# A fused two-layer graph kernel on eight cores: 512 unread bytes in DRAM behind each partition's run of adjacency cells

### What is the reference?

```python
def layer0(h, adj, weight, bias):          # h = relu(layernorm(x))
    a = adj + eye(4096)
    d = rsqrt(sum(a, axis=1))
    return (d[:, None] * a * d[None, :]) @ (h @ weight) + bias

def layer1(h, adj, W, B):                  # h = relu(layernorm(x))
    msg = h @ W + B
    sens = exp(-(1.0 / adj - 1.0) ** 2 / 0.5)
    return where(adj < 1.0, sens, 0.0) @ msg

x = x + layer0(relu(layernorm(x)), adj, ...)   # x: 4096 x 128 f32
x = x + layer1(relu(layernorm(x)), adj, ...)   # adj: 4096 x 4096 f32
```

### What does the change do?

The DRAM tensor `adj_cells` is laid out anew. Behind each partition's run of a load stand 128 f32 (512 bytes) that no transfer reads. For loads of four cells the start of a run is then 8.5 KB behind the start of the one before it, where it was 8 KB; for loads of one cell it is 2.5 KB where it was 2 KB. The host fills the gaps with zeros. What is read, the number and order of the transfers, their sizes, slots, semaphores and waits stay as they are, and so does the layout in SBUF. `adj_own` and the tokens keep their layout.

```diff
+ROW_GAP = P
...
     loads, work, slot_of, free_after, last_load = place()
-    firsts = list(accumulate([len(x.cells) for x in loads], initial=0))
-    adj_d = nc.dram_tensor("adj_cells", [firsts[-1] * P * CELL], f32, kind="ExternalInput").ap()
+    firsts = list(accumulate([P * (len(x.cells) * CELL + ROW_GAP) for x in loads], initial=0))
+    adj_d = nc.dram_tensor("adj_cells", [firsts[-1]], f32, kind="ExternalInput").ap()
...
-                src = adj_d[firsts[turn] * P * CELL:firsts[turn + 1] * P * CELL].rearrange("(p c e) -> p c e", p=P, e=CELL)
+                src = adj_d[firsts[turn]:firsts[turn + 1]].rearrange("(p r) -> p r", p=P)[:, 0:len(load.cells) * CELL]
+                src = src.rearrange("p (c e) -> p c e", e=CELL)
                 dst = cells_of(load).rearrange("p c a w -> p c (a w)")
                 if len(load.slots) > 1 and load.slots[1] - load.slots[0] == 1:
                     src = src.rearrange("p c e -> p (c e)")
...
-            "adj_cells": np.concatenate([np.stack([cells[cell] for cell in x.cells], axis=1).reshape(-1) for x in loads]),
+            "adj_cells": np.concatenate([np.pad(np.concatenate([cells[cell] for cell in x.cells], axis=1), ((0, 0), (0, ROW_GAP))).reshape(-1)
+                                         for x in loads]),
```

### What did one profiled run look like?

The page is one execution under the profiler, slowest core; times in us unless marked ns, Lnnn a source line. Parts: engine busy times, 40 slices in busy tenths (PEclk is TensorE's granted clock), DMA queues, the critical chain, the costliest instruction groups (busy, mean ns, idle before and its releaser), DMA issues.

```text
span 354.7 us, 4664 instructions; the slowest of 8 cores (350.8 to 354.7 us)
## 1 busy us (share of the span) xinstructions
PE 315.2 (89%) x1132; PEld 190.4 (54%) x1132; DVE 249.7 (70%) x430; ACT 153.3 (43%) x352; POOL 2.8 (1%) x20
## 2 busy tenths in 40 slices
PE   4993693977989699999998999999998899899996
PEld 1883441634646464646464656667663565556652
DVE  0389848968696867938988989969603986984440
ACT  2443130030320123031238909998748639859400
POOL 3000000000000000000000000000000000000000
PEclk9996797896999899999999999999999999999999
DMA  6999999999999999898998937537998210100000
GB/s 186 328 334 340 339 342 346 329 315 332 341 333 340 313 279 331 271 301 285 303 331 185 304 107 225 161 136 225 316 337 278 58 34 30 32 0 1 2 0 30
DMA packets 20522, 80.52 MB, mean 227 GB/s; under 512 B 2192, under 2 KB 2704, under 8 KB 14864
## 3 DMA queue, kind: packets, MB, share of 16 engines
q1 hardware_dynamic: 19488, 79.18, 68.1%
q10 hardware_dynamic: 1008, 1.05, 1.8%
HBM read 79.95 MB, written 0.26 MB: 226 GB/s over the span
## 4 chain that ended last, share of the span: by engine, by line
PE 40%; DMA 31%; DVE 15%; issue 6%; ACT 4%; SPq 3%; DVEq 1%; ACTq 0%
DMA store<-adj_cells 31%; PE bank L550 15%; PE bank L555 11%; PE bank L630 6%; PE bank L569 4%; DVE row_part L851 3%; DVE store L907 2%; DVE store L946 2%; SPq L465 1%; PE bank L620 1%; DVE row_part L861 1%; DVE store L942 1%; SPq L443 1%; PE bank L532 1%; DVE store L913 1%
## 5 line engine op out<-in xcount | busy, mean ns | idle before, releaser
L550 PE MATMUL bank<-store,support 128*128 128x512 f32 x300 | 140.0, 606 | 9.3 <-DMA store<-adj_cells 7.6
L550 PEld LDWEIGHTS bank<-store,support 128*128 128x128 f32 x300 | 57.1, 195 | 69.6 <-issue 68.4
L555 PE MATMUL bank<-store,support 128*128 128x256 f32 x296 | 73.8, 400 | 12.0 <-DMA store<-adj_cells 7.2
L555 PEld LDWEIGHTS bank<-store,support 128*128 128x128 f32 x296 | 58.5, 200 | 29.6 <-issue 22.3
L851 DVE TENSOR_TENSOR row_part<-row_part,store 128x1024 f32<-128x1024 f32 x40 | 49.0, 1224 | 17.2 <-DMA store<-adj_cells 14.6
L680 ACT ACTIVATE degree<-bank 128x2 f32<-128x2 f32 (+1 forms) x15 | 2.5, 168 | 129.9 <-PE bank L532 124.7
L569 PE MATMUL bank<-store,support 128*128 128x512 f32 x64 | 28.9, 594 | 1.6 <-ACT support L706 1.5
L630 PE MATMUL bank<-store 128*128 128x512 f32 x64 | 28.5, 593 | 0.0
L913 DVE TENSOR_TENSOR store<-store 128x1024 f32<-128x1024 f32 x16 | 19.2, 1221 | 7.1 <-ACT store L722 7.1
L900 DVE TENSOR_TENSOR store<-store 128x256 f32<-128x256 f32 (+3 forms) x28 | 22.0, 787 | 2.9
L929 DVE TENSOR_TENSOR own_sum<-own_sum,store 128x512 f32<-128x512 f32 x30 | 20.7, 691 | 4.1 <-DMA store<-adj_own 1.7
(11 more groups left out here) (94 smaller groups left out, 287.3 us busy)
## 6 DMA issues: line engine op xcount, KB each, us to landing
store<-adj_cells SPq DMA_DIRECT2D x38, 1024.0 KB, 14.6
store<-adj_cells SPq DMA_DIRECT2D x46, 256.0 KB, 10.1
store<-adj_own SPq DMA_DIRECT2D x8, 1024.0 KB, 7.2
store<-adj_cells SPq DMA_DIRECT2D x10, 768.0 KB, 12.4
store<-adj_cells SPq DMA_DIRECT2D x14, 512.0 KB, 10.5
store<-x_turned SPq DMA_DIRECT2D x8, 256.0 KB, 6.2
store<-x_tiles SPq DMA_DIRECT2D x5, 256.0 KB, 2.6
store<-x_tiles ACTq DMA_DIRECT2D x3, 256.0 KB, 11.0
```

The lines of the kernel that those rows point to most:

```text
L550: last = pe.matmul(bank[j][:, :].rearrange("p (h w) -> p h w", w=W), support[:, k, 0:D], cut, start=first, stop=False, skip_group_check=True)
L555: last = pe.matmul(bank[j][:, half], support[:, k, 0:D], store[:, slot, a, :], start=first and n == 0, stop=False, skip_group_check=True)
```

### How fast was the old version?

| | |
|---|---|
| time, median of 2 | 356.92 us (356.61 to 357.23) |
| the profiled execution's own time | 356.25 us |
| its span, slowest core (core 7) | 354.7 us |
| spans of the eight cores | 350.8 to 354.7 us |
| TensorE busy | 315.2 us (89%) |
| VectorE busy | 249.7 us (70%) |
| ScalarE busy | 153.3 us (43%) |
| packets of the main DMA queue | 19488, 79.18 MB, 68.1% of 16 engines' span |
| mean rate over the span | 227 GB/s |

### Faster or slower?

Run time went up by 0.69%.

With the gaps the kernel takes 360.35 us (median, 358.56 to 361.19) against 358.0 us of the kernel before in the same comparison: a ratio of 1.0069 with a 95% interval of 1.005 to 1.0088. It is slower by some 2.4 us, little but beyond the uncertainty of the measurement. The profiled execution took 361.19 us, that of before 356.25 us; these two lie 4.9 us apart where the medians lie 2.4 us apart, so a difference between just these two traces is easily read as too large.

The account below looks back on a forecast made before the run. Cell loads were taken to bound the first 140 us; with rate moving under 1%, at about 1.35 us per per cent, time would move under 1.5 us. Forecast 356.3 us, range 350.5 to 361 us; no itemised sum was given.

Parts of the forecast that it names:

- the shade less: Whole kernel: predicted time 356.3 us, with a chance of 0.77 of staying within 2%.
- I see no sign of transfers stalling on one another's addresses: Cell loads, first 140 us: changed distance of runs in DRAM moves the rate under 1%, the time under 1.5 us.
- The price: Windows up to 140 us, some 44.2 MB: one per cent of rate is worth about 1.35 us, at most 1.65 to 170.
- That a delay is worth nothing from 195 us on: From 195 to 262 us: TensorE busy for all 67 us, DMA engines at 0.69, so a changed rate is worth nothing.
- That the change acts through the loads: Loads of cells alone, which bound the first 140 us; no byte read, packet or wait is removed.
- The strongest way to a slower end: Cell loads: gaps spread loads over more memory rows or misalign runs; 6% less rate, about 8 us, some 366 us.
- The faster ending: Up to 140 us: 340 GB/s throughout, 130 us instead of 135, giving 352 us before TensorE takes some back.

### Why was the prediction wrong: a mean rate, and no term for the short runs?

The kernel became slower by 0.69% (0.5 to 0.88), 360.35 us against 358.0 us; forecast were 356.3 us, no change or a shade less, within 350.5 to 361 us. That the time lies in this range is owed to its width: the way was wrong, and the sum had no term for the shade less either.

**The main cause.** Unread bytes between the runs of a load cost time, and at 512 bytes mostly between short runs. With the 512-byte gaps behind runs of 2 and 4 KB alone the kernel took 360.95 us, 1.0058 times the time of before (1.0034 to 1.0082), which is most of the whole; behind runs of 6 and 8 KB alone 1.0021 (0.9992 to 1.0049). The traces of eight layouts agree: the 60 loads with runs of 2 and 4 KB took 62.4 to 63.8 us in sum, from one landing to the next, in the four kernels without gaps behind them and 65.6 to 67.3 us in the four with gaps. For the ten loads of 6 KB runs the 512 bytes added about 1 us (25.5 against 24.2 to 24.6). The change's 37 loads of 8 KB runs took 114.9 us where those of before took 116.8 us: so far as such a split of one trace can tell, the runs of 8 KB, 8.5 KB apart, which are most of the bytes, are not where the time went.

The page of the kernel before lists the loads by size (KB each, median us from issue to landing); seventy of the 108 have runs shorter than 8 KB:

```profile
store<-adj_cells SPq DMA_DIRECT2D x38, 1024.0 KB, 14.6
store<-adj_cells SPq DMA_DIRECT2D x46, 256.0 KB, 10.1
...
store<-adj_cells SPq DMA_DIRECT2D x10, 768.0 KB, 12.4
store<-adj_cells SPq DMA_DIRECT2D x14, 512.0 KB, 10.5
```

**What it is not.** With the same 64 KB per load gathered behind the load, so that the tensor is as large and each load begins at the same address, the kernel took 358.75 us, 1.0004 (0.9977 to 1.0031); so the cost comes from the gaps between the runs, not from size or place. With a gap of 2 KB behind runs of 2 and 4 KB, so that all runs begin at multiples of 2 KB, the ratio was 1.0079 (1.0056 to 1.0103); so it is not only that runs begin off the multiples of 2 KB.

**Point by point.**

- "I see no sign of transfers stalling on one another's addresses", so under 1% of rate and so under 1.5 us, is the step that failed. It argued from the mean rate of windows in which 8 KB runs make up most of the bytes. That rate did stay within 1%: over the eight cores 339.4 GB/s from 30 to 60 us and 318.1 from 100 to 140 us, against 338.7 and 316.9 with the gaps gathered behind each load. (Against the one trace of before it lay 0.9% and 2.4% lower, but so, and more, did that kernel, at the time of before.) The time rose by 2.4 us all the same, beyond the 1.5. The sum had no term for the seventy loads with shorter runs; a gap of 512 bytes is a quarter of a 2 KB run. In the traces the missing term is about 2 to 3 us for the 60 short loads and 1 us for the ten middle ones, part of which the large loads give back; on the time it is 2.4 us.
- The price, 1.35 us for one per cent of rate up to 140 us, was not tested by the change, as the rate did not move. With 2 KB behind runs of 6 and 8 KB alone the rate did fall, to 334 and 325 GB/s from 30 to 100 us against 339 and 336. There the cells landed 1.7 us later at 147 us than with the gaps gathered, as the price gives (1.3% of 30 us and 3.2% of 40 us), but 3.5 us later at 204 us, and the kernel took 5.5 us more than before. So time is lost behind 140 us too.
- That a delay is worth nothing from 195 us on, since TensorE is busy there without a break, did not hold on the slowest cores, as told below.
- That the change acts through the loads fits the runs, but the trace of the change itself does not show it: on the mean of the eight cores load 89 of the queue lands at 204.1 us and the last cells at 273.9 us, with the gaps gathered at 203.8 and 273.7 us. With 512 bytes behind 2 and 4 KB runs alone it is 205.5 and 275.7 us.
- The strongest way to a slower end, gaps that spread a load over more of the memory or misalign runs, had the right sign. The 6% for all loads, to 366 us, was too much. Whether its mechanism is at work no run shows.
- The faster ending, all windows at 340 GB/s, did not come.

**How the delay reaches the end.** On the slowest core traced, VectorE's waits for cells went from 26.7 to 30.2 us in sum, while TensorE's went from 14.8 to 14.4 us. The chain goes through VectorE: its row sums release the small degree matmuls, and these started at 197.80 us where they started at 194.34 us before. TensorE had then stood idle for 2.0 us, before for 1.1 us, and behind that its granted clock fell: 0.57 as a mean from 199 to 203 us, so it was at 1.2 GHz in place of 2.4 for most of this time. The sixteen matmuls there took 5.25 us where they took 3.56 us before. Behind them the products lag by 5.1 us (203.62 against 198.48 us), and the last large product by 5.2 us: the late row sums account for 3.5 us, and the rest came in this stretch.

The three slowest cores of that execution all show it (idle for 1.8 to 2.2 us near 196 us, then 3.4 or 6.8 us at 1.2 GHz), the other five do not. Such a fall near 196 us stands also on three or four cores each of the kernels with 512 bytes behind 2 and 4 KB runs alone, with 2 KB behind 6 and 8 KB runs alone and with 2 KB behind all; on no core before, with the gaps gathered, with 512 bytes behind the long runs alone or with 2 KB behind the short ones alone. These are one execution each, but the times on record fit: the slowest core's span was 358.7 us on the mean of 19 executions and 357.1 us in 48 of the kernel before beside the experiments, the mean core's 355.1 and 354.4 us. The slowest cores lose more than the mean core. The two traced executions lie further apart (356.25 and 361.19 us) than the medians, so the sizes from the traces are upper ones.

**What a single pair of traces suggested, and runs took back.** The mean rate of the eight cores from 30 to 60 us was 342.5 GB/s before and 339.4 after, which looked like slower 8 KB runs. With the gaps gathered behind the loads it was 338.7 GB/s too, at the time of before. That difference belonged to the traced execution, not to the layout. So did the lag of 2.1 us by which the last cells landed behind those of before.

**What stays open.** Why the memory answers later is not settled. When all 256 cells were read in runs of 2 KB, each cell a block of its own, the gaps changed neither the mean packet (103.4 ns without, 103.2 ns with) nor the rate from 30 to 60 us (312.5 and 314.1 GB/s), nor the landings of the 46 loads of one cell, which lie there as in this kernel (36.3 and 36.0 us in sum), and the time by 0.6% with overlapping intervals (1.0276 and 1.0339 of before). So a gap behind a short run is not slow as such; it seems to matter also how the other loads lie that flow beside them. Nor do the parts add up: 2 KB gaps behind 6 and 8 KB runs alone cost 1.55% (1.28 to 1.81), behind all runs 0.87% (0.46 to 1.28). The ten 6 KB loads took 28.9 us in sum against 24.5, about 4.4 us, where the time rose by 5.5 us; why the total with both gaps is smaller was not found.

**Rates and pitches.** The Trainium skill's page "HBM Reference", section Specifications (TRN2), gives about 358 GB/s to each core when both cores of a memory domain stream. The traces come to a little under it: 338 to 343 GB/s as a mean of the eight cores from 30 to 60 us with gaps of 512 bytes or none, with the DMA engines at least 98% busy. The Trainium skill's page "DMA: Bandwidth & Descriptors", section Latency and other measured facts, reports that row pitches at large powers of two, 512 KiB and up, lose rate and that 4 KiB of padding gave it back. No load here has such a pitch: it was the run itself, 2 to 8 KB, with nothing unread between, and padding had nothing to give back: the time rose by 0.69%.

### What carries over to other kernels?

Where loads bind, leave the runs of a load packed: a gap between them can cost something even if no more is read, and here 512 bytes did so mostly at the short runs, not at the long ones that make up the bytes; 2 KB did so behind runs of 6 and 8 KB as well (1.55%). When a change acts on all transfers, price each size of transfer by itself before the sum; the large ones fill the windows and hide the small. Differences of a per cent in one window of one trace need a control, such as the same bytes with the gap moved out of the way, before they are taken for a cause, and a wait is to be summed over all the lines that wait: one line can gain what the next one loses.

### What was not expected of the hardware?

- Runs of 6 KB that begin 8 KB apart are slow: with the 2 KB gap behind long runs alone the mean 6 KB packet took 344 ns and the load 2.89 us from landing to landing, with it behind all runs 315 ns and 2.72 us, against 288 to 302 ns and 2.42 to 2.46 us with the runs packed. The kernel took 1.55% and 0.87% longer.
- Reading the cells as 256 blocks of 2 KB runs, four times as many packets per large load, cost 2.76% (2.3 to 3.22); the rate from 30 to 60 us was 312.5 GB/s, where the kernels with runs up to 8 KB and no gaps between them had 339 to 343 GB/s.
- A short stop of TensorE late in the kernel had an aftermath: on three cores it stood idle for 1.8 to 2.2 us near 196 us, and the granted clock then lay at 1.2 GHz for 3.4 or 6.8 us, while matmuls of 256 columns took 634 ns in place of 379 ns. Not every such stop had it: with 2 KB behind all runs one core stood idle for 1.98 us there and kept its clock.
